# A transformer layer with differential attention: one stream of slots over four batches, heads laid out through DRAM, the widest tile combined by Pool

## Chip, cores and metric

The kernel runs on one core of a Trainium2 chip. The metric is the device time of one execution in microseconds (us). The engines are PE (TensorE, with its weight loads, PEld), DVE (VectorE), ACT (ScalarE), POOL (GpSimd) and SP (SyncE, which only issues DMAs here).

## What is computed

The reference is one layer of a vision tower on four sequences of 512 tokens of width 256 with a class token ahead of each: a gated token mixer, differential attention with 16 heads, and a mixture of 64 experts. The change touches the attention part. Cut to what matters:

```python
h = concatenate([cls_tok, tok(x)], axis=1)            # 4 x 513 x 256
x = layernorm(h)
q1, q2, k1, k2 = (x @ W for W in (Wq1, Wq2, Wk1, Wk2))   # 16 heads of 16
v = (x @ Wv)                                          # 16 heads of 32
a1 = softmax(causal(q1 @ k1.T * scale)); a2 = softmax(causal(q2 @ k2.T * scale))
att = a1 - lam_full * a2                              # two maps of a head are combined
y = einsum('bhqk,bkhd->bqhd', att, v)
y = (y - mean(y)) / sqrt(var(y) + eps) * (1 - LAMBDA_INIT)   # per head
h = h + y.reshape(...) @ Wc
h = h + experts(layernorm(h))                         # top 8 of 64, plus a shared expert
```

## The kernel before

The attention part goes over B = 4 batches. A batch has H = 16 heads, in NG = 2 groups of HG = 8 for which q and k are projected together. Each head has NQ = 4 query tiles of 128 rows, so SLOTS = 64 slots a batch: slot s is tile i = s % 4 of head n = s // 4, and its keys are the first 128 (i + 1). In a slot PE makes the scores of both maps (`scores`: two products and two mask additions), DVE takes the maximum of each (the reduction L765), and ACT takes the two exponents with their sums (L521). Four slots later DVE combines the two maps (L776), with coefficients that are made once a head (`coefs`); five slots later PE transposes the result (`turn`, L1008), DVE (even slots, L760) or ACT (odd slots, L507) copies it from PSUM, and seven slots later PE multiplies it with v (`values`, L1023). After the fourth tile DVE takes the head's y (L697, `take_y`). Eight heads later y is centred and scaled (`centre`, `spread`, `scale_y` on DVE, `head_scale` with L390 and L392 on POOL).

Everything else of the attention part is cut into pieces that are hosted in the slots: x and gu, to, xh, qk, qkt (tokens, normalisation, q and k of the next batch), v, yt and pc (output projection, L952, of the batch before), tt, tv, ty (the last token's row). `schedule` gives each piece a half slot. Each engine runs the same list in its own order. The queues are strict: an engine stands at the first instruction whose semaphore is short.

The head layout: q and k come from the projection as hi and lo parts with the heads on 16 partitions each, and a head's scores want them spread over 128. A "rp" piece does this with two products with the selection matrix `sel` (L916), one piece for q and one for k of each head. ACT copies q out in two halves (L474), DVE copies k (L643).

```python
        L_ATT, L_TURN, L_PV = NQ, NQ + 1, NQ + 3
        TAIL_SLOT = SLOTS + NQ - 1
```

These are the lags in slots. A batch ends with its pipeline drained; in the drain the scores of the next batch's last token are made (`tail_scores`), with one maximum and one exponent, and a loop (`Fori`) runs over the middle batches. SP issues the loads of x, the stores of h and o, and early on eight fills of x_pages (L331), a DRAM buffer of the expert phase.

## Time and profile before

| | |
|---|---|
| time of the kernel, median of 3 runs | 1528.19 us (1526.72 to 1531.44) |
| the profiled execution, its own time | 1542.45 us |
| its span from first to last instruction | 1540.5 us |
| granted clock of PE over the span | 0.853 |
| busy shares of the span | PE 79%, PEld 60%, DVE 60%, ACT 49%, POOL 27% |
| DMA moved | 145.78 MB |

A share of busy time is a mean over stages. The attention part lasts until about 915 us, the expert part fills the rest and is the same code in both kernels. POOL's 422.8 us are nearly all in the expert part. The granted clock is a share of full speed; 0.5 is 1.2 GHz and 1.0 is 2.4 GHz.

### The profile page before, as it was taken

To read this page: it belongs to the slowest core of one execution; us is meant where nothing else is said; L and a number is where in the kernel's file an instruction comes from. 1 tells how busy PE (TensorE), PEld (TensorE's weight loads), DVE (VectorE), ACT (ScalarE), POOL (GpSimd) and SP (SyncE) were. 2 spreads that over 40 slices of the span, in tenths; PEclk is the share of its full clock that TensorE was granted. 3 is DMA by queue.
4 is the path that set the end of the run, shared out by engine and by line. 5 is a ranking of instruction groups with operands and counts; after the bars stand their busy time and mean duration, and the time that the engine had idled before them with its cause. 6 is when DMAs were issued, how large, how long until landed. Compare 5 with 4: busy or idle time off the path is not lost. (4 is left out here: it accounts for less than half of the span.)

```text
span 1540.5 us, 23811 instructions
## 1 busy us (share of the span) xinstructions
PE 1209.7 (79%) x6408; PEld 923.9 (60%) x6408; DVE 921.9 (60%) x2560; ACT 760.2 (49%) x2127; POOL 422.8 (27%) x436
## 2 busy tenths in 40 slices
PE   6889989899999899988898994754153499978771
PEld 5556776666776677776666773533132387766661
DVE  4347775665767566767559772888801144456667
ACT  2156554465545474546456651243131377766671
POOL 0000110101111101111102111177775276655551
PEclk9889978898969898969899766587676799999996
DMA  9893000002000000000000003822224755666555
GB/s 219 272 351 128 22 8 1 1 1 69 11 5 1 2 15 1 15 1 1 1 14 1 1 1 104 267 98 109 106 109 137 235 166 177 181 219 188 188 164 195
DMA packets 121336, 145.78 MB, mean 95 GB/s; under 512 B 28922, under 2 KB 108417, under 8 KB 119182
## 3 DMA queue, kind: packets, MB, share of 16 engines
q1 hardware_dynamic: 103306, 107.74, 23.1%
q0 software_dynamic: 15616, 34.72, 6.2%
q10 hardware_dynamic: 2312, 2.10, 0.4%
q8 instruction: 45, 0.74, 0.2%
q14 instruction: 57, 0.47, 0.1%
HBM read 76.78 MB, written 76.07 MB: 99 GB/s over the span
## 5 line engine op out<-in xcount | busy, mean ns | idle before, releaser
L521 ACT ACTIVATE pr<-ps,negm 128x128 f32<-128x128 f32 (+3 forms) x512 | 265.7, 525 | 197.2 <-DVE negm L765 195.8
L765 DVE TENSOR_REDUCE negm<-ps 128x2 f32<-128x256 f32 (+3 forms) x256 | 209.5, 820 | 103.9 <-PE ps L998 103.6
L1317 POOL DMA_INDIRECT y_rows<-x2t x192 | 190.2, 991 | 142.1 <-ACT x2t L1391 74.1
L390 POOL TENSOR_TENSOR ysq<-y 128x512 f32<-128x512 f32 (+1 forms) x20 | 20.8, 1038 | 757.6 <-DVE y L715 757.6
L1023 PEld LDWEIGHTS ps<-v,att_t 128*128 128x128 f32 x1280 | 198.5, 220 | 47.1 <-issue 34.6
L1023 PE MATMUL ps<-v,att_t 128*128 128x32 f32 x1280 | 198.2, 290 | 19.2 <-DVE yraw L697 15.3
L996 PE MATMUL ps<-k,q 128*128 128x128 f32 (+3 forms) x512 | 194.8, 440 | 12.8 <-ACT q L474 4.9
L1310 POOL DMA_INDIRECT x_pages<-wres,slot x136 | 131.5, 967 | 66.2 <-issue 36.5
L1382 ACT COPY hsh<-wres 128x512 f32 x192 | 118.8, 619 | 62.6 <-issue 60.0
L1008 PE MATMUL ps<-ident,pr 128*128 128x128 f32 x640 | 133.5, 311 | 17.1 <-DVE pr L776 17.1
L1798 PE MATMUL ps<-hsh,hid 128*128 128x256 f32 x384 | 129.9, 421 | 16.4 <-DVE hid L1644 12.6
L776 DVE SCALAR_TENSOR_TENSOR pr<-pr,coef 128x128 f32<-128x128 f32 (+3 forms) x256 | 139.3, 545 | 2.3
L1785 PE MATMUL ps<-ident,x2t 128*128 128x128 f32 x384 | 81.9, 297 | 69.7 <-DMA x2t<-x_pages 69.5
L996 PEld LDWEIGHTS ps<-k,q 128*128 128x128 f32 x512 | 112.1, 221 | 38.2 <-issue 20.2
L1639 DVE COPY x2t<-ps 128x256 f32<-128x256 f32 x192 | 80.8, 421 | 81.9 <-PE ps L1785 78.6
L1785 PEld LDWEIGHTS ps<-ident,x2t 128*128 128x128 f32 x384 | 72.3, 199 | 94.5 <-issue 55.0
L998 PE MATMUL ps<-causal,identb 128*128 128x128 bf16 x512 | 123.8, 247 | 0.0
L1792 PE MATMUL ps<-x2t,hsh 128*128 128x128 f32 x768 | 123.0, 285 | 0.1
L1644 DVE TENSOR_TENSOR hid<-x2t 128x128 f32<-128x128 f32 x192 | 56.2, 293 | 106.5 <-ACT x2t L1387 98.5
L1008 PEld LDWEIGHTS ps<-ident,pr 128*128 128x128 f32 x640 | 96.5, 185 | 21.6 <-DVE pr L776 21.1
L1792 PEld LDWEIGHTS ps<-x2t,hsh 128*128 128x128 f32 x768 | 107.8, 203 | 0.6 <-DVE x2t L1639 0.5
L521 ACT ACTIVATION_READ_ACCUMULATOR pr<-ps,negm 128x1 f32 x512 | 101.5, 198 | 0.0
(267 smaller groups left out, 2069.6 us busy)
## 6 DMA issues: line engine op xcount, KB each, us to landing
x_pages<-empty_row SPq DMA_DIRECT2D x8, 3264.0 KB, 25.4
x2t<-x_pages SPq DMA_DIRECT2D x192, 128.5 KB
xraw<-in_x_dram SPq DMA_DIRECT2D x4, 2048.0 KB, 9.2
wres<-in_L_ffn_up_w_dram SPq DMA_DIRECT2D x8, 1024.0 KB, 11.9
wres<-in_L_ffn_down_w_dram SPq DMA_DIRECT2D x8, 1024.0 KB, 12.2
wsh<-y_rows SPq DMA_DIRECT2D x6, 1024.0 KB, 5.3
work<-y_rows SPq DMA_DIRECT2D x6, 1024.0 KB
wres<-y_rows SPq DMA_DIRECT2D x4, 1024.0 KB, 9.0
```

What stands on the lines that cost most here:

```text
L521: e = nc.scalar.activation(pr[:, n % 2, m, po[i]:po[i] + nk], score_view(i)[:, m, :], ACT.Exp, bias=negm[:, n % 2, i, m:m + 1], accum_out= ...
L765: nc.vector.tensor_reduce(negm[:, n % 2, i, :], score_view(i), AX_X, ALU.max, negate=True).then_inc(max_sb, 1)
L776: nc.vector.scalar_tensor_tensor(out=pr[:, n % 2, 0, cut], in0=pr[:, n % 2, 1, cut], scalar=coef[:, n % 2, i:i + 1], in1=pr[:, n % 2, 0, cut],
L996: nc.tensor.matmul(dst[:, m, :], q4[:, n % 2, m, P * i:P * (i + 1)], k4[:, n % 2, 0:nk], start=True, stop=False)
L998: last = nc.tensor.matmul(dst[:, m, P * i:nk], identb[:, :], causal[:, :], start=False, stop=True)
L1008: last = nc.tensor.transpose(ps[:, TP + c % 2, P * j:P * (j + 1)], pr[:, n % 2, 0, po[i] + P * j:po[i] + P * (j + 1)], ident[:, :])
L1023: last = nc.tensor.matmul(ps[:, YB, VD * i:VD * (i + 1)], att_t[:, po[i] + P * j:po[i] + P * (j + 1)], v[:, j, VD * n:VD * (n + 1)], start ...
L1310: nc.gpsimd.indirect_dma_start(xs[:, :], bass.IndirectOffsetOnAxis(slot[0:m, t, j:j + 1].bitcast(U32), 0), xc[0:m, k, j, :], None).then_in ...
L1317: nc.gpsimd.indirect_dma_start(ys[:, :], bass.IndirectOffsetOnAxis(xg[:, u, IDW:IDW + 1].bitcast(U32), 0), y[:, i % WB, :], None, bounds_c ...
L1785: last = nc.tensor.transpose(ps[:, u % 2, P * c:P * (c + 1)], xg[:, u, c:D:DC], ident[:, :])
L1792: last = nc.tensor.matmul(ps[:, 2 + u % 2, 0:P], wst[:, u % WB, I * c:I * (c + 1)], xgt[:, u % 2, c, :], start=(c == 0), stop=(c == DC - 1))
L1798: nc.tensor.matmul(ps[:, 4 + u % 2, 0:D], hid[:, u % 2, :], wst[:, u % WB, DC * I:WC], start=True, stop=True).then_inc(down_ps, 1)
```

## The change

The four batches become one stream of 4 x 64 = 256 slots, written out without a loop; a batch's first scores follow the last scores of the one before, and the pipeline is drained only at the end of the stream. The last token's scores move to slot 11 of each batch (`TAIL_SLOT`), in PSUM banks of their own. The lags grow to 5, 7 and 10 slots. `hosted` takes the place of `schedule`: at most one piece in a slot, in the order x, gu, yt and pc, to, tt, tv, ty, xh, qkt, qk, v. The v pieces are those of the next batch, so v has two buffers; batch 0 has its v pieces ahead of the stream.

The rp pieces and `sel` are gone. After each qk piece SP stores the split q or k to a DRAM buffer (`split_store`, four stores), and for each head it issues three loads that read it back in the wanted layout (`head_load`), into three buffers for q and k in place of two, so two heads ahead. These DMAs and the stores of h and o are issued by SP in the order of the slots.

The combination of the two maps of the widest tile (i = 3) is made by POOL with two operations of 128 x 512, a product and a sum, in place of DVE's one. The other three stay with DVE.

On DVE, `take_y` now stands first in its slot. The order inside a slot is on PE: scores, turn, (tail scores), piece, values; on DVE: y, copy, maximum, combination, piece; on ACT: copy, piece, exponents. The removed rp branches are in the kernel above.

```diff
+    head_dram = nc.dram_tensor("head_scratch", [2, 2, NG, HG, 2, 4, HS, S], F32, kind="Internal").ap()
...
+        QB = 3
+        q4 = sb("q4", [P, QB, 2, S], F32R)
+        k4 = sb("k4", [P, QB, S], F32R)
+        v = sb("v", [P, 2, NR, H * VD])
...
+        YB = 4
+        TP = (5, 7)
+        BG = 6
+        PIECE_BANK = (1, 3, BG, BG)
...
-        L_ATT, L_TURN, L_PV = NQ, NQ + 1, NQ + 3
-        last_slot = SLOTS - 1 + L_PV
-        TAIL_SLOT = SLOTS + NQ - 1
...
+        L_ATT, L_TURN, L_PV = NQ + 1, NQ + 3, NQ + 6
+        TAIL_SLOT = 11
+        PROJECT = L_PV + 4
+        END = B * SLOTS + L_PV + NQ
...
+        def hosted():
+            early = [("x", c, 1) for c in range(DC)] + [("gu", k, 1) for k in range(GU)]
+            middle = [(kind, i, -1) for kind, i in projection_pieces] + [("to", i, 1) for i in range(NR)]
+            tail = [("tt", 0, 0), ("tv", 0, 0), ("ty", 0, 0)]
+            late = ([("xh", i, 1) for i in range(NR)] + [("qkt", 0, 1)] + [("qk", j, 1) for j in range(2 * NG)]
+                    + [("v", i, 1) for i in range(NR)])
+            free = [sl for sl in range(SLOTS) if abs(sl - TAIL_SLOT) > 1]
+            todo = early + middle + tail + late
+            at, last_to = {}, 0
+            for j, (kind, i, dt) in enumerate(todo):
+                earliest = j * (SLOTS - 2) / len(todo)
+                if kind in ("yt", "pc"):
+                    earliest = PROJECT
+                if kind == "tt":
+                    earliest = TAIL_SLOT + NQ
                 if kind == "xh":
-                    first_half = stats_from + 2 * NQ
-                pace = PACE * 2 * TAIL_SLOT * done / total
-                k = min(f for f in free if f >= max(first_half, pace))
-                free = [f for f in free if f > k]
-                done += share
+                    earliest = max(earliest, last_to + NQ)
+                sl = min(f for f in free if f >= earliest)
+                free = [f for f in free if f > sl]
+                at[sl] = (kind, i, dt)
                 if kind == "to":
...
+        plan = hosted()
...
+            def split_store(b, j):
+                g, qk = divmod(j, 2)
+                sp.wait_ge(lo_sb, b * (2 * NG) + (j + 1))
+                if b >= 2:
+                    for k in range(QB):
+                        sp.wait_ge(head_in[k], 48 * len([n for n in range(H * (b - 1)) if n % QB == k]))
+                for c in range(4):
+                    part = c // 2 if qk == 0 else c % 2
+                    sp.dma_start(head_dram[b % 2, qk, g, :, :, c, :, :].rearrange("j m d n -> (j m) d n"),
+                                 (qs, ks)[qk][:, part, g, 0:S].bitcast(F32)).then_inc(split_out, 16)
+            def head_load(n):
+                b, g, j = n // H, n % H // HG, n % HG
+                sp.wait_ge(split_out, 64 * splits)
+                wait(sp, s_ps, NQ * (n - QB + 1))
+                for m in range(2):
+                    sp.dma_start(q4[4 * HS * m:4 * HS * (m + 1), n % QB, m, :].bitcast(F32),
+                                 head_dram[b % 2, 0, g, j, m].rearrange("c d n -> (c d) n")
+                                 ).then_inc(head_in[n % QB], 16)
+                sp.dma_start(k4[:, n % QB, :].bitcast(F32),
+                             head_dram[b % 2, 1, g, j].rearrange("m c d n -> (m c d) n")).then_inc(head_in[n % QB], 16)
...
-            sp.wait_ge(x_ps, 2 * DC)
...
+            for j in range(2 * NG):
+                split_store(0, j)
+                splits += 1
+                if j == 1:
+                    for n in range(QB):
+                        head_load(n)
+            for sl in range(B * SLOTS):
+                n = sl // NQ + QB - 1
+                if sl % NQ == 0 and QB <= n < B * H:
+                    head_load(n)
+                kind, i, t = piece_at.get(sl, (None, 0, 0))
+                if kind == "to":
+                    store(t, i, h_sb, h, h_dram, h_out)
+                elif kind == "pc":
+                    store(t, i, pc_sb, o, o_dram, o_out)
+                elif kind == "qk":
+                    split_store(t, i)
+                    splits += 1
+                elif kind == "x" and i == DC - 1 and t + 1 < B:
+                    sp.wait_ge(x_ps, (t + 1) * DC)
+                    load_x(sp, t + 1)
...
+            def combine(n):
+                i = NQ - 1
+                cut = slice(po[i], po[i + 1])
+                pool.wait_ge(coef_sb, 2 * n + 2)
+                nc.gpsimd.tensor_tensor(pr[:, n % 2, 1, cut], pr[:, n % 2, 1, cut],
+                                        coef[:, n % 2, i:i + 1].to_broadcast([P, po[NQ] - po[i]]), ALU.mult
+                                        ).then_inc(attp_sb, 1)
+                pool.wait_ge(attp_sb, 2 * n + 1)
+                nc.gpsimd.tensor_tensor(pr[:, n % 2, 0, cut], pr[:, n % 2, 0, cut], pr[:, n % 2, 1, cut], ALU.add
+                                        ).then_inc(attp_sb, 1)
...
+            for sl in range(END):
+                c = sl - L_ATT
+                if 0 <= c < B * SLOTS and c % NQ == 1:
+                    combine(c // NQ)
...
+            for sl in range(END):
+                c = sl - L_TURN
+                if 0 <= c < B * SLOTS and c % 2 == 1:
+                    i = c % NQ
+                    act.wait_ge(att_ps, c + 1)
+                    wait(act, pv_ps, c - NQ + 1)
+                    nc.scalar.copy(att_t[:, po[i]:po[i + 1]], ps[:, TP[1], 0:P * (i + 1)]).then_inc(attt_odd, 1)
+                if sl in piece_at:
+                    piece(*piece_at[sl], PIECE_BANK[sl % NQ])
+                if sl % SLOTS == TAIL_SLOT and sl < B * SLOTS:
+                    tail_exp(sl // SLOTS)
+                if sl < B * SLOTS:
+                    n, i = divmod(sl, NQ)
+                    nk = P * (i + 1)
+                    act.wait_ge(max_sb, sl + 1)
...
+            for sl in range(END):
+                c = sl - L_PV
+                if 0 <= c < B * SLOTS and c % NQ == NQ - 1:
+                    take_y(c // NQ)
+                c = sl - L_TURN
+                if 0 <= c < B * SLOTS and c % 2 == 0:
+                    i = c % NQ
+                    dve.wait_ge(att_ps, c + 1)
+                    wait(dve, pv_ps, c - NQ + 1)
+                    nc.vector.tensor_copy(att_t[:, po[i]:po[i + 1]], ps[:, TP[0], 0:P * (i + 1)]
+                                          ).then_inc(attt_even, 1)
+                if sl < B * SLOTS:
+                    n, i = divmod(sl, NQ)
+                    dve.wait_ge(s_ps, sl + 1)
+                    nc.vector.tensor_reduce(negm[:, n % 2, i, :], score_view(i), AX_X, ALU.max, negate=True
+                                            ).then_inc(max_sb, 1)
+                if sl % SLOTS == TAIL_SLOT and sl < B * SLOTS:
+                    tail_max(sl // SLOTS)
+                c = sl - L_ATT
+                if 0 <= c < B * SLOTS:
+                    n, i = divmod(c, NQ)
+                    if i == 0:
+                        coefs(n)
+                    cut = slice(po[i], po[i + 1])
+                    if i < NQ - 1:
+                        nc.vector.scalar_tensor_tensor(out=pr[:, n % 2, 0, cut], in0=pr[:, n % 2, 1, cut],
+                                                       scalar=coef[:, n % 2, i:i + 1],
+                                                       in1=pr[:, n % 2, 0, cut], op0=ALU.mult, op1=ALU.add
+                                                       ).then_inc(att_sb, 1)
+                if sl in piece_at:
+                    piece(*piece_at[sl], PIECE_BANK[sl % NQ])
+                if sl % SLOTS == TAIL_SLOT + 2 and sl < B * SLOTS:
+                    tail_combine(sl // SLOTS)
+                if sl in norm_at:
+                    normalise(*norm_at[sl])
+                if sl in centre_at:
+                    centre(*centre_at[sl])
+                if sl - 1 in centre_at:
+                    spread(*centre_at[sl - 1])
+                if sl - 3 in centre_at:
+                    scale_y(*centre_at[sl - 3])
...
+                    pe.wait_ge(head_in[n % QB], 48 * (n // QB + 1))
...
+                if i < NQ - 1:
+                    pe.wait_ge(att_sb, (NQ - 1) * n + i + 1)
+                else:
+                    pe.wait_ge(attp_sb, 2 * n + 2)
...
+            for sl in range(END):
+                if sl < B * SLOTS:
+                    scores(sl)
+                if 0 <= sl - L_TURN < B * SLOTS:
+                    turn(sl - L_TURN)
+                if sl % SLOTS == TAIL_SLOT and sl < B * SLOTS:
+                    tail_scores(sl // SLOTS, sl)
+                if sl in piece_at:
+                    if sl % SLOTS in (TAIL_SLOT + 2, TAIL_SLOT + 3) and PIECE_BANK[sl % NQ] == BG:
+                        pe.wait_ge(texp_sb, sl // SLOTS + 1)
+                    run(*piece_at[sl], PIECE_BANK[sl % NQ])
+                if 0 <= sl - L_PV < B * SLOTS:
+                    values(sl - L_PV)
```

The queue of SP at the start: h_scratch is where h is stored, x_pages<-empty_row are the fills, xraw is the next batch's x. Before:

```order
L299 DMA xraw<-in_x_dram 128x4x1024 [waits x_ps]
L323 DMA h_scratch<-h 128x256 [waits h_sb] x4
L323 DMA h_scratch<-h 1x256 [waits h_sb]
L331 DMA x_pages<-empty_row 128x24x272 [waits empty_sb]
L331 DMA x_pages<-empty_row 128x24x272 x7
```

After, the same place:

```order
L307 DMA h_scratch<-h 128x256 [waits h_sb] x4
L307 DMA h_scratch<-h 1x256 [waits h_sb]
L339 DMA x_pages<-empty_row 128x24x272 [waits empty_sb]
L339 DMA x_pages<-empty_row 128x24x272 x7
L319 DMA head_scratch<-qs 8x16x512 [waits lo_sb]
L319 DMA head_scratch<-qs 8x16x512 x3
L319 DMA head_scratch<-ks 8x16x512 [waits lo_sb]
L319 DMA head_scratch<-ks 8x16x512 x3
L327 DMA q<-head_scratch 64x512 [waits split_out]
L327 DMA q<-head_scratch 64x512
L330 DMA k<-head_scratch 128x512
```

Behind the fills stand now four stores of the split q and four of the split k of the first group, and then a head's three loads.

DVE's queue inside the stream, over the four slots of a head. Before (L765 maximum, L643 the copy of k, L776 combination, L697 y, L760 copy of the transposed tile, L687 and L689 coefficients):

```order
L776 SCALAR_TENSOR_TENSOR pr<-pr,coef 128x384
L697 TENSOR_TENSOR yraw<-ps,rc 128x128 [waits pv_ps]
L765 TENSOR_REDUCE negm<-ps 128x2 [waits s_ps]
L776 SCALAR_TENSOR_TENSOR pr<-pr,coef 128x512
L760 COPY att_t<-ps 128x384 [waits pv_ps,att_ps]
L765 TENSOR_REDUCE negm<-ps 128x2 [waits s_ps]
L687 RECIPROCAL rc<-lsum 128x8 [waits exp_sb]
L689 SCALAR_TENSOR_TENSOR coef<-lsum,neg_lam,rc 128x4 [waits coef_sb]
L776 SCALAR_TENSOR_TENSOR pr<-pr,coef 128x128 [waits coef_sb]
```

After (L762 maximum, L774 combination, L689 y, L757 copy, L679 and L681 coefficients):

```order
L762 TENSOR_REDUCE negm<-ps 128x2 [waits s_ps]
L689 TENSOR_TENSOR yraw<-ps,rc 128x128 [waits pv_ps]
L757 COPY att_t<-ps 128x384 [waits pv_ps,att_ps]
L762 TENSOR_REDUCE negm<-ps 128x2 [waits s_ps]
L679 RECIPROCAL rc<-lsum 128x8 [waits attp_sb,y_sb,exp_sb]
L681 SCALAR_TENSOR_TENSOR coef<-lsum,neg_lam,rc 128x4 [waits coef_sb]
L774 SCALAR_TENSOR_TENSOR pr<-pr,coef 128x128 [waits coef_sb]
L762 TENSOR_REDUCE negm<-ps 128x2 [waits s_ps]
L774 SCALAR_TENSOR_TENSOR pr<-pr,coef 128x256
L757 COPY att_t<-ps 128x128 [waits pv_ps,att_ps]
```

The take of y stood behind a maximum's slot work and directly ahead of the next maximum; now it stands ahead of a copy and a maximum. The copy of k and the combination of 128x512 are gone.

PE's queue in one slot of tile 1 (256 keys) and the start of the next. Before (L996 and L998 scores, L1023 values, L1008 turn, L916 a piece rp):

```order
L996 MATMUL ps<-k,q 128x256 [waits exp_sb]
L998 MATMUL ps<-causal,identb 128x128
L996 MATMUL ps<-k,q 128x256
L998 MATMUL ps<-causal,identb 128x128
L1023 MATMUL ps<-v,att_t 128x32 [waits attt_even]
L1023 MATMUL ps<-v,att_t 128x32 x2
L1008 MATMUL ps<-ident,pr 128x128 [waits attt_even,att_sb]
L916 MATMUL ps<-qs,sel 128x512 [waits lo_sb]
L916 MATMUL ps<-qs,sel 128x512
```

After (L949 and L951 scores, L967 turn, L810 and L881 a hosted piece, L982 values):

```order
L949 MATMUL ps<-k,q 128x256 [waits exp_sb]
L951 MATMUL ps<-causal,identb 128x128
L949 MATMUL ps<-k,q 128x256
L951 MATMUL ps<-causal,identb 128x128
L967 MATMUL ps<-ident,pr 128x128 [waits attt_even,att_sb]
L967 MATMUL ps<-ident,pr 128x128 x2
L810 MATMUL ps<-ident 32x2 [waits tatt_sb]
L881 MATMUL ps<-ident,pt 128x16 x4
L881 MATMUL ps<-ident,pt 1x16
L982 MATMUL ps<-v,att_t 128x32 [waits attt_odd]
L982 MATMUL ps<-v,att_t 128x32 x3
```

The values stood right behind the scores; now the turn and the hosted piece are ahead of them and they close the slot.

## Rows read from the trace of the kernel before

**Rows 1.** Stretches between first maxima: stretch, length, busy us (instructions) by engine, PEclk, DMA share, GB/s

```profile
89.20:300.70 211.50, 191.65 (x1063) 144.31 (x1062) 142.67 (x320) 115.41 (x354) 17.18 (x10) 0.90 0.23 73
300.70:525.00 224.30, 204.94 (x1126) 154.21 (x1126) 146.92 (x328) 119.12 (x364) 21.19 (x12) 0.89 0.05 15
525.00:749.40 224.40, 206.26 (x1126) 154.57 (x1126) 146.70 (x329) 119.09 (x364) 21.12 (x12) 0.89 0.02 6
749.40:915.00 165.60, 149.99 (x848) 112.58 (x848) 125.10 (x264) 105.09 (x329) 19.68 (x10) 0.86 0.01 4
```

**Rows 2.** SP queue in time, a load (KB, us to landing), two stretches as above

```profile
47.97 62.96 SPq L331 DMA_DIRECT2D x_pages<-empty_row  x8
...
wv<-in_L_attn_Wv_dram SPq DMA_DIRECT2D x1, 512.0 KB, 5.0
...
122.00:124.00 2.00, 1.77 (x16) 1.36 (x15) 2.00 (x5) 1.10 (x5) 0.00 (x0) 1.00 1.13 350
...
126.00:128.00 2.00, 2.00 (x11) 0.80 (x9) 0.48 (x2) 1.09 (x4) 0.00 (x0) 1.00 0.05 14
```

**Rows 3.** DVE in order of time, around the end of batch 0

```profile
281.82 1.23 DVE L765 TENSOR_REDUCE negm<-ps 128x2 f32<-128x1024 f32 x1
...
300.65 0.42 DVE L765 TENSOR_REDUCE negm<-ps 128x2 f32<-128x256 f32 x1 [0.46 <-PE ps L998]
```

**Rows 4.** Groups of the stream (xcount | busy us, mean ns | idle), and PEld in time

```profile
L765 DVE TENSOR_REDUCE negm<-ps 128x2 f32<-128x1024 f32 x64 | 78.1, 1221 | 34.7 <-PE ps L998 34.7
...
L765 DVE TENSOR_REDUCE negm<-ps 128x2 f32<-128x512 f32 x64 | 44.0, 688 | 33.8 <-PE ps L998 33.8
...
L760 DVE COPY att_t<-ps 128x384 f32<-128x384 f32 x63 | 34.6, 550 | 0.0
...
L697 DVE TENSOR_TENSOR yraw<-ps,rc 128x128 f32<-128x128 f32 x62 | 17.6, 284 | 4.9 <-PE ps L1023 4.6
...
L521 ACT ACTIVATION_READ_ACCUMULATOR pr<-ps,negm 128x1 f32 x511 | 101.3, 198 | 0.0
L521 ACT ACTIVATE pr<-ps,negm 128x512 f32<-128x512 f32 x128 | 86.9, 683 | 126.3 <-DVE negm L765 126.3
...
L521 ACT ACTIVATE pr<-ps,negm 128x256 f32<-128x256 f32 x128 | 59.5, 471 | 31.9 <-DVE negm L765 31.6
...
L996 PE MATMUL ps<-k,q 128*128 128x512 f32 x128 | 63.2, 552 | 4.9 <-ACT q L474 4.9
...
333.08 1.60 PEld L952 LDWEIGHTS ps<-wc,yt 128*128 128x128 f32 x8
...
338.07 1.09 PEld L1023 LDWEIGHTS ps<-v,att_t 128*128 128x128 f32 x8
```

**Rows 5.** Groups of what leaves PE and DVE

```profile
L916 PE MATMUL ps<-qs,sel 128*128 128x512 f32 x126 | 52.1, 500 | 0.0
...
L776 DVE SCALAR_TENSOR_TENSOR pr<-pr,coef 128x512 f32<-128x512 f32 x63 | 46.8, 742 | 0.0
...
L643 DVE CAST k<-ps 128x512 fp32r<-128x512 f32 x63 | 43.1, 684 | 3.2 <-PE ps L916 3.2
```

**Rows 6.** DVE in order of time, a head of batch 3

```profile
837.99 0.40 DVE L765 TENSOR_REDUCE negm<-ps 128x2 f32<-128x256 f32 x1
...
843.24 1.23 DVE L765 TENSOR_REDUCE negm<-ps 128x2 f32<-128x1024 f32 x1
...
845.50 0.42 DVE L765 TENSOR_REDUCE negm<-ps 128x2 f32<-128x256 f32 x1
```

**Rows 7.** Groups of POOL in the stream

```profile
L392 POOL TENSOR_TENSOR yrs<-ysum,neg_half 128x16 f32<-128x16 f32 x15 | 43.5, 2900 | 32.3 <-DVE ysum L726 32.3
L390 POOL TENSOR_TENSOR ysq<-y 128x512 f32<-128x512 f32 x15 | 15.6, 1040 | 702.7 <-DVE y L715 702.7
```

**Rows 8.** Two stretches of batch 3, columns as in the first group

```profile
872.00:884.00 12.00, 12.00 (x53) 10.29 (x54) 7.57 (x15) 6.52 (x20) 0.00 (x0) 0.50 0.00 1
848.00:860.00 12.00, 9.95 (x69) 7.80 (x68) 11.31 (x25) 8.54 (x28) 3.94 (x2) 1.00 0.01 1
```

More of the change, by code:

```diff
@@ new lines, in vit_layer @@
+        tail_centre = min(c for c in range(max(slot_of[("ty", 0, 0)], slot_of[("yt", NR - 1, -1)]) + 1, SLOTS)
+                          if all(abs(c - NQ * HG * k - L_PV) >= NQ for k in range(NG + 1)))
+        centres = sorted([(SLOTS * b + tail_centre, b, 0) for b in range(B)]
+                         + [(SLOTS * b + NQ * HG * k + L_PV - 1, b, k) for b in range(B) for k in range(1, NG + 1)])
+        turn_of = {(b, k): n for n, (_, b, k) in enumerate(centres)}
+        centre_at = {sl: (b, k) for sl, b, k in centres}
@@ L954, in piece, with bank_free, tail_scores @@
                     last.then_inc(pc_ps, 1)
-            def tail_scores(b):
-                wait(pe, exp_sb, b * SLOTS)
+            before = {}
+            def bank_free(bank):
+                if before.get(bank) is not None:
+                    ready, value = left(*before[bank])
+                    pe.wait_ge(ready, value)
+                    before[bank] = None
+            def tail_scores(b, sl):
+                bank_free(BG)
+                wait(pe, attt_odd, (sl - L_TURN + 1) // 2)
                 pe.wait_ge(qblk_sb, b + 1)
                 pe.wait_ge(lo_sb, b * (2 * NG) + 2 * NG)
-                for a, z, bank in ((0, S, 0), (S, T + 1, 1)):
+                for a, z, bank in ((0, S, BG), (S, T + 1, TP[1])):
                     for g in range(NG):
```

384 lines of the change are left out of this document (93 added, 291 removed).

## The prediction

> **What bounds the kernel now.** I read first the four batches of the attention stream in the view of stretches, cut where each batch's first maximum starts. The reader should see in [rows 1] that PE is busy 205 of 224 us in the two middle batches while DVE has 147 and ACT 119, and that the last batch, which carries no token or projection work for a next one, takes 166 us with DVE at 125. So PE's queue sets the pace of batches 0 to 2, and DVE's that of the bare heads of batch 3: there one head takes 7.51 us from its first maximum to the next one's [rows 6], with DVE hardly idle. Second, the DVE rows around the end of a batch: between its last maximum at 281.82 and the next batch's first at 300.65 lie 18.8 us [rows 3], where the same step inside a batch takes 2.3 (843.24 to 845.50) [rows 6], since the pipeline drains and the tail scores are computed in between. A boundary costs some 16 us. Third, the queue rows of the start: SP issues the fill of x_pages from 47.97 on, all 16 DMA engines are busy with it at 350 GB/s until about 125, and the first maximum starts at 89.2 [rows 1], in the middle of the fill [rows 2]. The routing and expert phases behind the stream are the same code in both kernels and don't enter the sum.
>
> **The start.** The repartition of q and k goes through DRAM now, on SP's queue and behind the fill. Eight fills of 3264 KB are 26 MB; at 350 GB/s they end at about 126 as before. Behind them in the same queue stand the first eight split stores (2 MB, 6 us at the same rate), then the wait for their landing and head 0's three loads, 0.5 MB. The 512 KB load of wv took 5.0 us from issue to landing [rows 2]; I take 2 us for the stores to be confirmed and 5 us for the load. The first score can start at 126 + 6 + 2 + 5 = 139, its maximum at 139.5 instead of 89.2: **+50 us**, in which PE has only the five v pieces to do. A bound below: if the stores somehow overtook the fill, nothing is lost here (-50 from the sum). I see no reason in the rows for it: the fills themselves queue one behind another.
>
> **What is taken off.** 128 repartition pieces of two matmuls each leave PE. Their busy time is 52.1 us for one of the two halves [rows 5], about 103 for both, 0.82 us for a piece; the weight loads of such a pair take half that, so 0.4 to 0.82 us, and I take 0.6: 77 us of PE's time, or 19 a batch. With them go ACT's two half copies and DVE's k copy (0.684 us a head). The widest combination (0.742 us a head) leaves DVE too [rows 5]. Two POOL operations of that size take its place; the POOL product of the same shape in the trace took 1.040 us [rows 7], so 2.1 us a head on an engine that has 17 to 21 us of work in a batch [rows 1]; PE's transposes want the result five slots after the coefficients, some 12 us. That is covered, even with the 2.9 us power that stands in POOL's queue once in four heads [rows 7]. What is late next if the cover fails is the turn of the widest tile, one slot in four. The three inner boundaries go: 3 x 16 = 48 us, but the tail scores with their maximum and exponent stay in the stream, at slot 11 of all four batches, about 7 us each (28). The five v pieces of batch 0 move into the idle start (8 us).
>
> **What the new order adds.** This is the step on which I rest the forecast. Before, DVE's queue takes y (L697) at the end of a slot and PE issues the value products ahead of the next scores, so the wait holds nothing up. After, take_y stands first in DVE's slot 4n+1, ahead of a copy and that slot's maximum, and it waits for the value products that PE issues last in the same slot, behind the hosted piece. So once in every head DVE, and with it ACT, stand until PE is through the slot. I follow the chain from the last value product of a head to that of the next (each DVE or ACT row starts about 0.08 us before the one ahead ends). DVE: y 0.28, copy of 384 columns 0.55, maximum over 512 0.69 [rows 4], together 1.3. ACT: two exponents of 256 columns at 0.47 + 0.20 [rows 4], 1.0 net. PE: the widest scores, 0.99 for the pair of 512 [rows 4] and the mask and one transpose, 1.2. DVE: a narrow copy and the maximum over 1024, 0.2 + 1.2. ACT: two exponents of 512 at 0.68 + 0.20, 1.45 net. PE: the next head's second scores, three transposes and eight value products, of which eight weight loads span 1.09 [rows 4], 2.1 in all with the last result. With five handovers of 0.1 that is **9.0 us for a bare head**, against 7.5 now.
>
> A batch is 16 such heads, 144 us. Pieces come on top, by slot. A heavy one (four matmuls of 512 columns or eight of 256) takes 1.6 us, the length of its eight weight loads in the row of L952 [rows 4]. From the plan that the code makes I count 31 heavy pieces in a middle batch: 7 in slots 4n+1, which lie wholly on the chain (12 us); 19 in slots 4n+3 and 4n, where PE has 1.5 us to spare beside maximum and exponent and where two in a row cost 2.0 and one alone 0.4 to 1.3, taken as 1.0 each (19); 5 in slots 4n+2 at 0.7 (3.5). The 14 light pieces cost 3, the tail's product 3, the small matmuls of the last token's q and k 5, the tail scores 7. Centring in DVE's slot 4n+1 delays the next maximum, 1.4 us four times (6). PE at 1.2 GHz in light stretches 4. Sum 206.5, against 224.4. Batch 0 has no projection (-6): 200 against 211.5. Batch 3: 144, projection 6, tail pieces 4, tail scores 7, centring 6, and 8 for the lower clock in its bare heads: 175 against 165.6, so slower. The lower clock is not free: in the stretch from 872 PE is busy 12.00 of 12 us at 0.50, where at full clock, from 848, it is busy 9.95 of 12 [rows 8]: in the low stretch PE has no time left to give. All four: 788 against 825.8 [rows 1], **-38 us**. One more microsecond for the restart of PE after its idle time.
>
> Together: +50 - 38 + 1 = **+13 us**. The profiled execution took 1542.45 us (span 1540.5), 14 above the median of the timed runs; added to the median, 1528.2 + 13 = **1541**. About 0.3% (4.6 us) is what a measurement of this kernel can tell from no change.
>
> **The rivals.**
> *The old pace holds (faster).* If DVE's wait for the value products falls mostly into time in which PE is the late one anyway, each batch keeps its present length less what is taken off: 211.5 - 16 + 7 - 19 - 8 = 175.5; twice 224.4 - 16 + 7 - 19 = 196; 165.6 + 7 - 12 = 161 (bare heads there gain only DVE's two operations). Sum 728, -98, with the start -47: 1481. For it: PE is busy nine tenths of the batch, and DVE has the slack. Against it: the two queues' orders. It decides above the measured median if the chain costs more than 47 us in 64 heads, 0.7 us a head.
> *The stores are slower than the fill (slower still).* A split store writes 8 x 16 rows of 2 KB. If only half of the DMA engines work on it, 2 MB take 12 us, not 6, and the 6 MB for the other groups 36 us; head 3's load waits for all of them and lands at about 182 where head 3 could start at 172. +6 and +9: 1556. The rows here have no store of this form. The Trainium skill (DMA: Bandwidth & Descriptors, Why a DMA increments its semaphore by 16 and not by 1) says that a copy is spread over the largest number of engines up to 16 that divides the slowest dimension of both sides, which here is 8; by it the sum would be +28, without it +13.
> *POOL and DVE get in each other's way.* POOL's first product starts with DVE's narrow combination, both after the coefficients. If one stands while the other runs, DVE loses up to 1.04 us a head [rows 7], 67 us in all, of which I would expect a third on the chain: 1563. Of what was there before nothing decides it: POOL's products of that width are 15 in the whole stream [rows 7]. The Trainium skill (SBUF — State Buffer, Who interferes with whom) says that a DVE instruction with two SBUF inputs and a GpSimd one that reads SBUF lock each other out for a whole instruction; by it this rival holds, without it it costs nothing.
>
> **How the numbers follow.** The chain as computed 0.38 (1520 to 1560 by its own bounds: 0.4 or 0.82 for a piece, a head of 8.7 or 9.3), the old pace 0.30, slow stores 0.20, POOL against DVE 0.12. The likeliest gives 1541. The range reaches down to the old pace and a little past it and up past the two slower cases, 1475 to 1575. Faster: the old pace and the lower edge of the chain, 0.35. Within 0.3%: 0.10. Slower: 0.55.
>
> **What would show it.** The first maximum at 139 to 146, not near 90 (the start). In a bare head of batch 3: 9 us or more between narrow maxima, and DVE's idle time ahead of yraw ended by PE, some 1 to 2 us a head (the chain); 7 us there would speak for the old pace. A middle batch near 206 us, without the 18.8 us between its last maximum and the next batch's first. POOL rows of 1.04 us and combinations of unchanged length, or not. I am wrong if the stream takes under 760 us from first maximum to last, or if the fill no longer stands ahead of the first scores.

## The result and the profile after

The changed kernel takes 1655.87 us (median of 4 runs, 1654.48 to 1660.3), against 1529.82 us for the kernel before: 1.0823 times its time (95% interval 1.0781 to 1.0865), 126 us slower, where 13 us were forecast. The profiled execution has a span of 1658.6 us and a granted clock of 0.775, where it was 0.853. (One correction to the description of the kernel: the 16 heads lie in four groups of four, HG = 4 and NG = 4, and y is centred after every four heads; the counts of stores and loads in the prediction are made with that.)

The four batches of the stream, each from its first maximum, columns as in [rows 1]:

```profile
141.50:378.80 237.30, 194.85 (x927) 146.99 (x927) 132.78 (x275) 95.24 (x318) 52.38 (x40) 0.74 0.33 109
378.80:604.30 225.50, 194.52 (x1063) 148.66 (x1063) 140.92 (x297) 100.89 (x333) 58.94 (x44) 0.85 0.28 89
604.30:829.20 224.90, 194.26 (x1063) 148.33 (x1062) 140.91 (x296) 100.64 (x332) 58.92 (x44) 0.85 0.25 80
829.20:1027.40 198.20, 181.12 (x846) 148.60 (x846) 126.23 (x247) 86.25 (x299) 57.46 (x42) 0.59 0.14 41
```

The stream starts at 141.5 instead of 89.2, as forecast (139.5), and takes 885.9 us instead of 825.8, where 788 were forecast. Behind it the kernel needs 631 us, where it was 625.5. So the start behaved and the stream is 98 us longer than forecast: by 37, 19, 18 and 23 us in the four batches. In the same rows PEclk went from 0.90, 0.89, 0.89, 0.86 to 0.74, 0.85, 0.85, 0.59, and PE is busy 764.8 us, where it was 752.8, although the repartition products left it. These took about 103 us: 52.1 for the q half [rows 5] and 51.0 for the k half.

The start, in order of time: SP's queue (fills, stores of the split q and k, a head's first loads), then the first maximum, then PE's scores of head 3, which answer to [rows 2]:

```profile
47.82 62.89 SPq L339 DMA_DIRECT2D x_pages<-empty_row  x8
110.75 11.47 SPq L319 DMA_DIRECT2D head_scratch<-qs  x4
122.26 4.14 SPq L319 DMA_DIRECT2D head_scratch<-ks  x4
136.05 1.16 SPq L327 DMA_DIRECT2D q<-head_scratch  x2
...
141.50 0.42 DVE L762 TENSOR_REDUCE negm<-ps 128x2 f32<-128x256 f32 x1 [63.13 <-PE ps L951]
...
185.99 0.45 PE L949 MATMUL ps<-k,q 128*128 128x128 f32 x1 [15.42 <-DMA k<-head_scratch]
```

The stores stand behind the fills, and head 3 waits 15.4 us more for its loads, until 186, since they stand behind the stores of three more groups. How fast these go, in a stretch with fills alone and one with stores alone:

```profile
120.00:124.00 4.00, 0.00 (x0) 0.00 (x0) 0.00 (x0) 0.00 (x0) 0.00 (x0) 0.50 1.13 353
144.00:168.00 24.00, 21.91 (x112) 16.98 (x112) 15.86 (x27) 13.75 (x48) 4.65 (x4) 0.93 0.53 201
```

The fills keep the DMA engines busy at 1.13 and 353 GB/s; the stores at 0.53 and 201 GB/s, half of them.

The end of batch 0 on DVE, as in [rows 3], has no gap any more, and the chain of one head is seen right behind it in batch 1 (maximum over 256, y, next head's maximum over 256):

```profile
376.18 1.21 DVE L762 TENSOR_REDUCE negm<-ps 128x2 f32<-128x1024 f32 x1
...
378.83 0.42 DVE L762 TENSOR_REDUCE negm<-ps 128x2 f32<-128x256 f32 x1 [0.92 <-PE ps L951]
```

```profile
447.20 0.41 DVE L762 TENSOR_REDUCE negm<-ps 128x2 f32<-128x256 f32 x1
451.38 0.29 DVE L689 TENSOR_TENSOR yraw<-ps,rc 128x128 f32<-128x128 f32 x1 [3.77 <-PE ps L982]
...
457.63 0.41 DVE L762 TENSOR_REDUCE negm<-ps 128x2 f32<-128x256 f32 x1
```

Between the last maximum and the next batch's first are 2.65 us instead of 18.8. In the head from 447.20 DVE stands 3.77 us ahead of y, for the value products. Over the stream, DVE's groups (answering to [rows 4, 5]) and POOL's:

```profile
L774 DVE SCALAR_TENSOR_TENSOR pr<-pr,coef 128x128 f32<-128x128 f32 x64 | 62.1, 970 | 2.3
...
L774 DVE SCALAR_TENSOR_TENSOR pr<-pr,coef 128x256 f32<-128x256 f32 x64 | 39.9, 624 | 0.0
L774 DVE SCALAR_TENSOR_TENSOR pr<-pr,coef 128x384 f32<-128x384 f32 x64 | 38.8, 607 | 0.0
...
L689 DVE TENSOR_TENSOR yraw<-ps,rc 128x128 f32<-128x128 f32 x64 | 18.6, 291 | 200.6 <-PE ps L982 200.6
...
L422 POOL TENSOR_TENSOR pr<-pr 128x512 f32<-128x512 f32 x64 | 84.9, 1326 | 5.0
L418 POOL TENSOR_TENSOR pr<-pr,coef 128x512 f32<-128x512 f32 x64 | 66.6, 1040 | 488.9 <-DVE coef L681 488.9
```

DVE is idle 200.6 us ahead of y, 3.1 us a head, where it was 4.9 us in all. The 128x128 combination takes 0.970 us on average (0.352 before) and the 128x256 one 0.624 (0.474 before). In the head ahead of the one shown above, the first of them starts together with POOL's product and lasts 1.23 us:

```profile
442.70 1.23 DVE L774 SCALAR_TENSOR_TENSOR pr<-pr,coef 128x128 f32<-128x128 f32 x1
...
442.74 1.04 POOL L418 TENSOR_TENSOR pr<-pr,coef 128x512 f32<-128x512 f32 x1 [12.54 <-DVE coef L681]
```

Last, two bare heads (no hosted piece), the fifth of batch 0 and the second of batch 3:

```profile
204.70:215.60 10.90, 10.48 (x48) 9.01 (x47) 6.56 (x12) 4.46 (x17) 2.31 (x2) 0.50 0.07 17
840.20:851.00 10.80, 10.39 (x48) 8.91 (x47) 6.53 (x13) 5.08 (x19) 2.31 (x2) 0.50 0.17 52
```

Both run at 1.2 GHz and take 10.8 to 10.9 us, and PE is busy in all but 0.4 us of them. In the second DVE waits 4.2 us ahead of y, but there is next to no time left on PE that a shorter wait could give back. The fourth experiment has the first of these heads at the higher clock.

### The profile page after: what moved, and what is told of

It reads as the page before. It is cut to its first block and busy times, and to the rows that moved or that the text cites. A ratio compares the mean times of both kernels' runs of the same rounds, so it can differ in the third digit from the quotient of the medians.

```text
span 1658.6 us, 22559 instructions
## 1 busy us (share of the span) xinstructions
PE 1225.3 (74%) x6152; PEld 952.9 (57%) x6152; DVE 897.7 (54%) x2399; ACT 686.4 (41%) x1999; POOL 573.6 (35%) x564
## 5 line engine op out<-in xcount | busy, mean ns | idle before, releaser
L949 PE MATMUL ps<-k,q 128*128 128x128 f32 (+3 forms) x512 | 222.2, 491 | 151.4 <-DMA k<-head_scratch 77.7
L762 DVE TENSOR_REDUCE negm<-ps 128x2 f32<-128x256 f32 (+3 forms) x256 | 208.1, 813 | 89.1 <-PE ps L951 89.1
L982 PEld LDWEIGHTS ps<-v,att_t 128*128 128x128 f32 x1280 | 228.8, 252 | 37.0 <-issue 34.0
L418 POOL TENSOR_TENSOR pr<-pr,coef 128x512 f32<-128x512 f32 x64 | 66.6, 1040 | 488.9 <-DVE coef L681 488.9
L949 PEld LDWEIGHTS ps<-k,q 128*128 128x128 f32 x512 | 129.9, 255 | 162.5 <-issue 104.5
L982 PE MATMUL ps<-v,att_t 128*128 128x32 f32 x1280 | 219.2, 311 | 0.0
L967 PE MATMUL ps<-ident,pr 128*128 128x128 f32 x640 | 147.0, 339 | 3.7 <-ACT pt L508 2.1
L774 DVE SCALAR_TENSOR_TENSOR pr<-pr,coef 128x128 f32<-128x128 f32 (+2 forms) x192 | 140.7, 733 | 2.3
L951 PE MATMUL ps<-causal,identb 128*128 128x128 bf16 x512 | 138.5, 273 | 0.0
L689 DVE TENSOR_TENSOR yraw<-ps,rc 128x128 f32<-128x128 f32 x64 | 18.6, 291 | 200.6 <-PE ps L982 200.6
## 6 DMA issues: line engine op xcount, KB each, us to landing
xraw<-in_x_dram SPq DMA_DIRECT2D x4, 2048.0 KB, 10.9
```

Of the source, the lines that this page charges most:

```text
L762: nc.vector.tensor_reduce(negm[:, n % 2, i, :], score_view(i), AX_X, ALU.max, negate=True).then_inc(max_sb, 1)
L774: nc.vector.scalar_tensor_tensor(out=pr[:, n % 2, 0, cut], in0=pr[:, n % 2, 1, cut], scalar=coef[:, n % 2, i:i + 1], in1=pr[:, n % 2, 0, c ...
L949: nc.tensor.matmul(dst[:, m, :], q4[:, n % QB, m, P * i:P * (i + 1)], k4[:, n % QB, 0:nk], start=True, stop=False)
L951: last = nc.tensor.matmul(dst[:, m, P * i:nk], identb[:, :], causal[:, :], start=False, stop=True)
L967: last = nc.tensor.transpose(ps[:, TP[c % 2], P * j:P * (j + 1)], pr[:, n % 2, 0, po[i] + P * j:po[i] + P * (j + 1)], ident[:, :])
L982: last = nc.tensor.matmul(ps[:, YB, VD * i:VD * (i + 1)], att_t[:, po[i] + P * j:po[i] + P * (j + 1)], v[:, b % 2, j, VD * n:VD * (n + 1)] ...
```

## The experiments

Gains are ratios to the kernel before, taken off 1.0823 and multiplied by 1530 us.

**One cost at a time, in the changed kernel.** The combination back on DVE:

```diff
-                    if i < NQ - 1:
-                        nc.vector.scalar_tensor_tensor(...)
+                    nc.vector.scalar_tensor_tensor(...)
-                if 0 <= c < B * SLOTS and c % NQ == 1:
-                    combine(c // NQ)
```

> The changed kernel with the combination of the widest tile back on DVE; POOL makes none. Theory (the two engines stand while each other's wide operation runs): the 128x128 combination falls from 0.97 to 0.35 us and the 128x256 one from 0.62 to 0.47, 49 us less for DVE, against 47 us for the 64 wide combinations it takes back; the first lie on the chain of a head, the last does not, so 20 to 40 us come off: about 1625 us. Rival (PE at 1.2 GHz is the bound and DVE's time is free): within 8 us of 1656.

1637.49 us, ratio 1.0703 (1.0641 to 1.0765): 18 us off, just under the 20 to 40 that were expected. DVE's groups:

```profile
L769 DVE SCALAR_TENSOR_TENSOR pr<-pr,coef 128x512 f32<-128x512 f32 x64 | 47.5, 742 | 0.0
...
L769 DVE SCALAR_TENSOR_TENSOR pr<-pr,coef 128x256 f32<-128x256 f32 x64 | 32.9, 514 | 0.0
...
L769 DVE SCALAR_TENSOR_TENSOR pr<-pr,coef 128x128 f32<-128x128 f32 x64 | 22.5, 352 | 2.3
L685 DVE TENSOR_TENSOR yraw<-ps,rc 128x128 f32<-128x128 f32 x64 | 18.6, 291 | 199.5 <-PE ps L974 199.5
```

The 128x128 combination is back at 0.352 us and the 128x256 one at 0.514 (0.474 in the kernel before), so nearly all of their added length came from POOL. The idle time ahead of y stays at 199.5.

DVE's take of y behind the maximum:

```diff
-                c = sl - L_PV
-                if 0 <= c < B * SLOTS and c % NQ == NQ - 1:
-                    take_y(c // NQ)
...
                     nc.vector.tensor_reduce(negm[:, n % 2, i, :], score_view(i), AX_X, ALU.max, negate=True
                                             ).then_inc(max_sb, 1)
+                c = sl - L_PV
+                if 0 <= c < B * SLOTS and c % NQ == NQ - 1:
+                    take_y(c // NQ)
```

> The changed kernel with DVE's take of y moved from the head of its slot to behind that slot's maximum. Theory (the wait for the value products holds back the maximum and ACT behind it): idle time ahead of yraw, 200 us in all, falls by half or more, and 30 to 50 us come off: about 1615. Rival (PE is late anyway and sets the pace at its low clock): idle time only moves to the maximum, and the time stays within 8 us of 1656.

1616.75 us, ratio 1.0548 (1.0501 to 1.0595): 42 us off. The narrow maximum and y:

```profile
L759 DVE TENSOR_REDUCE negm<-ps 128x2 f32<-128x256 f32 x64 | 26.8, 418 | 99.0 <-PE ps L951 99.0
...
L689 DVE TENSOR_TENSOR yraw<-ps,rc 128x128 f32<-128x128 f32 x64 | 18.5, 289 | 52.6 <-PE ps L982 52.2
```

The wait ahead of y fell by 148 us (14 of them are now ahead of the narrow maximum, which had 85.5), and 42 came out at the end. What is left is PE: two heads of batch 1, from 417.56 on, take 9.02 and 9.64 us at a clock of 1.00, and a bare head of batch 3, from 950.61 on, 10.24 at 0.50, all with PE busy throughout.

The same wait from PE's side, value products directly behind the scores:

```diff
                     scores(sl)
+                if 0 <= sl - L_PV < B * SLOTS:
+                    values(sl - L_PV)
...
                     run(*piece_at[sl], PIECE_BANK[sl % NQ])
-                if 0 <= sl - L_PV < B * SLOTS:
-                    values(sl - L_PV)
```

> The changed kernel with PE's value products directly behind the scores of the slot, ahead of the turn and the hosted piece; DVE's order is left. Theory (DVE waits because PE makes what it wants last in the slot): the same wait shortened from the other side, by the turn and the piece in one slot of four, some 1 us a head: 40 to 60 us off, about 1605. Rival (PE's own time is the bound): nothing, 1650 to 1660.

1621.11 us, ratio 1.0574 (1.0527 to 1.0622): 38 us off, just under the range expected.

```profile
L762 DVE TENSOR_REDUCE negm<-ps 128x2 f32<-128x256 f32 x64 | 26.6, 416 | 111.3 <-PE ps L951 111.2
L689 DVE TENSOR_TENSOR yraw<-ps,rc 128x128 f32<-128x128 f32 x64 | 18.6, 290 | 116.9 <-PE ps L982 116.9
```

Two independent ways to take that wait away give 42 and 38 us: the new order of the queues is a cause.

The fills spread over batches 0 and 1:

```diff
-            for k in range(0, PAGES, PAGES // 8):
-                sp.dma_start(xs[...], empty_row[...]).then_inc(pages_out, 16)
...
             for sl in range(B * SLOTS):
+                k = (sl - 4 * NQ) // (2 * NQ)
+                if sl % (2 * NQ) == 1 and 0 <= k < 8:
+                    k *= PAGES // 8
+                    sp.dma_start(xs[...], empty_row[...]).then_inc(pages_out, 16)
```

> The changed kernel with the eight fills of x_pages issued one in every second head from slot 17 on instead of all ahead of the first split store. Theory (the start lost 52 us to the fills ahead in SP's queue): the first maximum starts at 90 to 100 us instead of 141.5, and 40 to 50 us come off: about 1610. Rival (later loads then stand behind the fills and give it back): first maximum early, but 15 us or less come off, 1640 or more.

1620.89 us, ratio 1.0561 (1.0495 to 1.0626): 40 us off. The first maximum starts at 87.1, 54 us earlier; batch 0 takes 247 us instead of 237: at its end PE waits 9.0 and 5.9 us for a head's loads, which stand behind a fill and the next batch's stores. Batch 1 is 3 us longer, and the last two keep their length within 2 us. The expectation held by the ratio (35 us by the medians are less than it said), with 13 of the 54 us given back in batches 0 and 1, as the rival described it.

This run also shows what the clock costs. Its fifth head of batch 0 has the same instructions in the same order as the one shown above:

```profile
150.77:159.74 8.97, 6.39 (x48) 5.59 (x47) 6.61 (x12) 4.51 (x17) 2.31 (x2) 0.88 0.77 238
```

At a clock of 0.88 it takes 8.97 us and PE is busy 6.39 of them; at 0.50 it took 10.9 with PE busy 10.5. DVE waits 2.29 us ahead of y in it. With the combination back on DVE, in the first experiment, the same head takes 8.31 us at 1.00.

The layout of the DRAM buffer:

```diff
-    head_dram = nc.dram_tensor("head_scratch", [2, 2, NG, HG, 2, 4, HS, S], ...
+    head_dram = nc.dram_tensor("head_scratch", [2, 2, NG, HG, 2, HS, 4, S], ...
-                    sp.dma_start(head_dram[b % 2, qk, g, :, :, c, :, :].rearrange("j m d n -> (j m) d n"),
+                    sp.dma_start(head_dram[b % 2, qk, g, :, :, :, c, :].rearrange("j m d n -> (j m d) n"),
```

> The changed kernel with the DRAM buffer laid out so that a split store's target is 128 rows of one stride (it was 8 blocks of 16 rows), and a head's load one block; bytes and counts of DMAs are the same, and q and k rows of a head are permuted alike. Theory (a store of 8 blocks keeps only half of the DMA engines busy, share 0.52 at 203 GB/s): the share goes to about 1 and the rate to 350 GB/s, the step of 27.9 us at head 2 of batch 0, which waits for the stores of three groups, shortens to 15 to 18, the first maximum comes 3 to 5 us earlier, and 12 to 20 us come off in all: about 1640. Rival (small packets are the limit, whatever the layout): share and rate as they are, 1650 to 1660.

1637.52 us, ratio 1.0646 (1.0577 to 1.0715): 27 us off by the ratios, 18 by the medians, where 12 to 20 were expected. The stretch of stores again:

```profile
144.00:168.00 24.00, 21.28 (x120) 17.09 (x118) 15.09 (x28) 11.49 (x40) 4.65 (x4) 0.97 1.03 342
```

The stores move the same bytes in the same number of DMAs: the share is 1.03 and the rate 342 GB/s, and the step of 27.9 us at head 2 is 13.1. By the rule of the Trainium skill (DMA: Bandwidth & Descriptors, Why a DMA increments its semaphore by 16 and not by 1), which the prediction weighed, the 8 blocks allow 8 engines and the 128 rows 16; this pair of runs agrees, with shares of 0.53 and 1.03.

**One part of the change alone, in the kernel before.** POOL's combination; the coefficients' wait and the turn's are changed as in the change:

```diff
+                todo += [(NQ * n + L_ATT, (n,)) for n in range(H)]
...
+                    if isinstance(k, tuple):
+                        combine(b, k[0])
...
+                        if i < NQ - 1:
+                            nc.vector.scalar_tensor_tensor(...)
```

> The kernel before with one part of the change alone: POOL makes the combination of the widest tile, with the same two operations, DVE the other three. Theory (DVE and POOL stand during each other's wide operation): DVE's 128x128 combination goes from 0.35 to about 0.97 us and the 128x256 one from 0.47 to about 0.62, 49 us, against 47 us that DVE gives up; nothing is won in batches 0 to 2, where PE is the bound, and the time is 0 to 15 us above 1530. Rival (the loss belongs to the new order of slots): the two combinations keep their length, and the time is 0 to 20 us below 1530.

1560.36 us, ratio 1.0138 (1.0056 to 1.022): 21 us slower than before (9 to 34), where 0 to 15 were expected.

```profile
L793 DVE SCALAR_TENSOR_TENSOR pr<-pr,coef 128x128 f32<-128x128 f32 x64 | 64.7, 1011 | 2.3
...
L793 DVE SCALAR_TENSOR_TENSOR pr<-pr,coef 128x256 f32<-128x256 f32 x64 | 42.4, 663 | 0.0
```

POOL's share of the change is a loss by itself; the old last batch, where DVE was the bound, goes from 163 to 178 us.

Half of the repartition products taken away: this kernel leaves out the low part of the split q and k, and the rest of the kernel before is as it is:

```diff
-                    for part in range(2):
-                        last = nc.tensor.matmul(dst, sel[:, qk, part, j, :], src[:, part, g, 0:S],
-                                                start=(part == 0), stop=(part == 1))
+                    nc.tensor.matmul(dst, sel[:, qk, 0, j, :], src[:, 0, g, 0:S], start=True, stop=True)
```

> The kernel before with one of the two products of each repartition piece left out, so that the heads get the high part of the split q and k only (the low part is left out of the computation). PE has 128 products of 0.49 us less, 63 us at the clock they ran at. Theory (PE's queue is the bound in batches 0 to 2, and what is taken off it pays, less what a lower clock takes back): 15 to 40 us faster than before, the granted clock falls from 0.853 to 0.82 or 0.84. Rival (the clock takes all of it back): within 8 us of before, clock under 0.82. Second rival (the clock has nothing to do with it): 45 to 60 us faster, clock 0.85.

1533.34 us (12 runs), ratio 1.0006 (0.9976 to 1.0037): nothing. PE's groups in the stream, in the kernel before and then in this one:

```profile
L996 PE MATMUL ps<-k,q 128*128 128x256 f32 x510 | 194.0, 440 | 11.2 <-ACT q L474 4.9 <-ACT pr L521 3.2 <-issue 2.1
L1023 PE MATMUL ps<-v,att_t 128*128 128x32 f32 x1246 | 190.6, 288 | 19.2 <-DVE yraw L697 15.3 <-ACT att_t L507 2.1 <-DVE att_t L760 1.9
L1008 PE MATMUL ps<-ident,pr 128*128 128x128 f32 x627 | 129.8, 308 | 17.1 <-DVE pr L776 17.1
L998 PE MATMUL ps<-causal,identb 128*128 128x128 bf16 x510 | 123.2, 247 | 0.0
```

```profile
L994 PE MATMUL ps<-k,q 128*128 128x256 f32 x510 | 204.1, 459 | 14.3 <-ACT q L474 7.6 <-ACT pr L521 3.7 <-issue 1.9
L1021 PE MATMUL ps<-v,att_t 128*128 128x32 f32 x1262 | 201.2, 295 | 17.9 <-DVE yraw L697 14.4 <-ACT att_t L507 2.1 <-DVE att_t L760 1.0
L1006 PE MATMUL ps<-ident,pr 128*128 128x128 f32 x636 | 138.9, 323 | 11.4 <-DVE pr L776 11.4
L996 PE MATMUL ps<-causal,identb 128*128 128x128 bf16 x510 | 127.9, 255 | 0.0
...
L915 PE MATMUL ps<-qs,sel 128*128 128x512 f32 x63 | 34.5, 548 | 0.0
L915 PE MATMUL ps<-ks,sel 128*128 128x512 f32 x63 | 33.9, 539 | 3.6 <-ACT q L474 3.6
```

The repartition went from 103.1 us [rows 5] to 68.4, so 35 us left PE; the four other groups went from 637.6 to 672.1. A few records more of them are in the stretch; with the counts of before and the new means they are 32 us longer. The granted clock fell from 0.853 to 0.836. Expected were 15 to 40 us off; that failed. The rival that nothing comes out is what was measured, though the clock fell less than it said. The clock is not all of it: here is a head of batch 2 at full clock, first in the kernel before, then in this one.

```profile
557.38:568.89 11.51, 11.44 (x74) 8.75 (x73) 7.11 (x15) 7.72 (x25) 0.00 (x0) 1.00 0.07 24
```

```profile
552.28:563.57 11.29, 10.99 (x72) 8.38 (x71) 7.11 (x15) 7.61 (x25) 0.00 (x0) 1.00 0.07 25
```

PE has 0.45 us less to do and the head is 0.22 us shorter, so half of it turned into waiting. How much of the 35 us each of the two took is not separated.

**PE's clock in the changed kernel.** Products added whose result is overwritten:

```diff
+                for _ in range((2, 1, 1, 1)[i]):
+                    nc.tensor.matmul(ps[:, TP[c % 2], 0:2 * P], wk[:, 0, 0:P], wk[:, 0, 0:2 * P], start=True, stop=True)
                 for j in range(i + 1):
                     last = nc.tensor.transpose(...)
```

> The changed kernel with five products of 128x128 by 128x256 a head added on PE, ahead of the transposes that overwrite their result: about the streaming that the repartition had (four of 512 columns in a faster form), 2.1 us a head at full clock. Theory (PE's clock fell because the repartition left): the granted clock over the span rises from 0.775 to 0.83 or more, and the time changes by -30 to +20 us although PE has 137 us more to do. Rival (the clock fell because of the waits, and more work only adds): clock under 0.80 and 60 to 130 us more.

1671.09 us, ratio 1.086 (1.0789 to 1.0931), within the interval of the changed kernel's 1.0823; the clock over the span is 0.858, where it was 0.775. A middle and the last batch:

```profile
378.90:613.20 234.30, 216.31 (x1224) 167.12 (x1223) 140.16 (x298) 101.39 (x333) 59.59 (x44) 0.93 0.27 86
...
848.90:1041.70 192.80, 168.02 (x1006) 136.04 (x1004) 127.20 (x248) 87.84 (x301) 57.44 (x42) 0.90 0.14 40
```

320 more products, some 137 us of work at full clock, cost 6 us by the ratios (-12 to +23, from the ends of the intervals) and 15 by the medians. The middle batches are 9 and 11 us longer, and the last batch is shorter than without them (192.8 against 198.2). Those of its bare heads that run at a clock of 1.00 take 9.8 to 10.1 us instead of 10.8. The theory held: the clock had fallen with the wide products, and comes back with such work.

**Together.** All five mends:

> All five mends together in the changed kernel: combination on DVE, y behind the maximum, value products behind the scores, fills spread, stores of 128 rows. Single gains so far 18, 39, 35 and 35 us, the second and third being the two ends of one wait. If they add but for that: 1656 - 18 - 50 - 35 - 15 = 1538, level with the kernel before. Rival (PE at its low clock is the floor under all of them): 1560 or more.

1519.49 us, ratio 0.9894 (0.9826 to 0.9961): about 1% faster than the kernel before, and below the 1538 that were expected.

```profile
86.20:282.10 195.90, 180.30 (x929) 134.65 (x928) 129.52 (x290) 95.57 (x318) 17.11 (x10) 0.81 0.63 206
282.10:482.90 200.80, 188.85 (x1073) 143.50 (x1072) 137.53 (x313) 100.47 (x329) 21.04 (x12) 0.88 0.47 151
...
684.20:883.10 198.90, 175.80 (x842) 141.95 (x843) 119.75 (x265) 88.67 (x302) 19.67 (x10) 0.62 0.13 39
```

The stream starts at 86.2 and takes 797 us, 29 less than before. Its last batch is no shorter than in the changed kernel: 199 us at a clock of 0.62, with PE busy 176 of them, and its bare heads at 0.50 take 11.9 us. Whether that clock is what holds it up is tested with the added products, five or two a head:

> The kernel with all five mends (1519 us) and the five added products of 256 columns a head on PE, whose results are overwritten. In it PE is busy at 1.2 GHz through most of the last batch (granted clock 0.62, 11.1 to 11.9 us for a bare head). Theory (this clock is now the floor of that batch): clock there 0.85 or more and the last batch, 199 us, comes down by 10 to 20, while the first three gain less than the added work costs; 1500 to 1530 in all. Rival (the clock is no bound): each batch longer by up to 34 us, 1560 to 1650.

> As the kernel with all five mends and added products, but two a head in place of five. Theory (the clock stays high if PE streams enough beside the value products, and less added work is enough for it): between 1495 and 1525, last batch under 190 us. Rival (two are too few to change the clock): 1520 to 1570, clock as in the kernel without them.

1600.8 us (1.0361, 1.032 to 1.0402) and 1585.36 us (1.0253, 1.0197 to 1.0308), both far above 1519. Expected were 1500 to 1530 and 1495 to 1525: both missed, and the second lies above its rival's 1570 too. The span's clock is 0.849 and 0.806 (0.805 without): five products raise it and still cost 71 us; two raise nothing and cost 55. So my theory failed in this kernel: adding work is no way to buy the clock. Why it costs so much more here than in the changed kernel is not shown. In batch 1, where both run at full clock, a head (the fifth) goes from 10.2 to 12.1 us here, and from 9.9 to 11.4 there. POOL's part put back into the mended kernel:

> The kernel with four of the five mends: POOL keeps the combination of the widest tile. It prices that part of the change in an order of slots where DVE no longer waits for the value products. Theory (DVE and POOL stand during each other's operations): 10 to 30 us above 1519, combination of 128x128 at 0.97 us. Rival (the price of 18 us in the changed kernel came only with its wait for y): within 5 us of 1519.

1530.54 us, ratio 0.9915 (0.9883 to 0.9947). The medians are 11 us apart, the ratios 3, and the intervals overlap: not settled. The 128x128 combination is at 0.970 us again, and the profiled stream takes 813 us instead of 797.

## Why the prediction was wrong

Slower was right, the size was not: +126 against +13, outside the range.

- **The start (+50):** right. First maximum at 141.5, forecast 139.5; the fills ahead of the stores are shown as its cause by the fourth experiment. The 1 us for the restart of PE has no row behind it; the first head takes 8.5 us at a clock of 0.64 after PE's idle time, and 6.8 at 1.00 in the fourth experiment.
- **The clock (20 us in the sum):** this is the step that failed. The chain and the pieces were priced by rows at full clock, with 4 us for each of the first three batches and 8 for the last added for time at 1.2 GHz. The same bare head takes 8.97 us at 0.88 and 10.9 at 0.50, and bare heads of the last batch stand at 10.8, where 9.0 was counted: in a whole batch of them that is some 29 us, not 8. For the stream an estimate: granted clocks of 0.74, 0.85, 0.85 and 0.59 mean about 425 of 886 us at 1.2 GHz, if the clock is always at one of its two levels; if all of that cost what it costs the bare head, 1.9 of 10.9 us, it would be 75 us.
- **What is taken off PE (77 us, 19 a batch):** the sum of the chain doesn't use it; it entered the bounds and the old pace, which gave the range its low end. It took the duration of the removed products as time won. The twelfth experiment shows that in the kernel before this does not hold: 35 us gone, 32 to 35 us more for the rest, and no change of time. The experiment with added products says the same from the other side.
- **The chain through y (9.0 us a head):** the mechanism was right, with both its ends tested (42 and 38 us). The number 9.0 came out by luck: without POOL, which the chain left out, the head of 8.97 us takes 8.31 (at 1.00 instead of 0.88, so a little of the 0.7 us may be the clock). The wait was bigger than written, 3.1 us a head against 1 to 2, since it grows with the lower clock: 2.29 us in the head at 0.88, 4.2 in one at 0.50.
- **Boundaries:** right, 18.8 us became 2.65.
- **The slow stores:** named as a rival at +15, and given nothing in the sum; real at 18 to 27 us. In the sum the 24 stores of the other three groups cost nothing.
- **POOL and DVE:** a rival at +22 with a chance of 0.12; real, 18 us in the changed kernel and 21 in the kernel before (3 to 11, not settled, in the mended one). The Trainium skill (SBUF — State Buffer, Who interferes with whom) says the later of such a pair stands until the first is through; the 128x128 combination, 0.62 us longer on average for POOL's product beside it, agrees in its length. Which of the two came first its rows don't tell, as they start 0.04 us apart.

The rivals were treated as alternatives though nothing kept them from holding together: added to the forecast, the two make 1541 + 15 + 22 = 1578, still 78 us short. In the profile, the stream missed by 98 us. The single mends shortened it by 25 (POOL), 21 (stores) and 46 or 37 (the wait, part of which the chain already had). The rest, 50 us or so, is the clock together with the wait: about what the estimate above leaves when the 20 us counted are taken off, but no run separates the two. Without the wait PE becomes the bound at either clock, which is why of 148 us of wait removed only 42 came out.

## What to carry to other kernels

In the kernel before, work that left a nearly full PE was not worth its duration, and the granted clock fell with it. Before counting such work, look at how low the clock is already in the stretches without it, and price what remains at the lower level. Several named costs that don't exclude each other belong in the sum with their chances, not beside it. An operand that an engine takes once a head should not stand ahead of what the others wait for, and a store to DRAM is worth laying out so that its slowest dimension has many rows.

## What the runs showed that was not expected

Half of the repartition's products can leave the kernel before with no change of time (1.0006). A DVE operation of 0.35 us grows to 0.97 to 1.01 beside a POOL one of 1.04 us. The clock fell in stretches in which PE was busy nearly throughout: from 840.2 to 851.0 it is at 1.2 GHz and busy 10.39 of 10.8 us with narrow value products, transposes and weight loads, so a busy PE is not by itself one at full clock.
